# VectorE's five middle batches written out in place of its loop, in a fused attention and feed-forward layer

## The chip, the cores and the metric

The kernel runs on one core of one Trainium2 chip. The time is the device time of one execution in microseconds (us); the median of the runs is compared. The profile is one further execution, taken by the hardware profiler.

## The reference, cut to what matters

A pre-norm layer on X of shape (8 batches, 512 tokens, 256 channels):

```
x = x + attention(layernorm(x))   # 16 query heads, 4 key/value heads of 64; causal,
                                  # window of 64 keys plus the first 4 keys
x = x + ffn(layernorm(x))         # layer norm, W1 (1024x256) rounded to three values, + b1,
                                  # gelu, layer norm, W2 (256x1024) rounded likewise, + b2
```

The change touches only the attention part, which runs batch by batch.

## The kernel before, in words

Every engine runs its own instruction stream, and the streams meet at semaphores. One batch of attention is a body of 9 rounds (`ROUNDS`). A round handles two units (a unit is 60 queries of four key/value-sharing heads; the first and last ones of a sequence differ in size) and a few jobs, which are the larger matrix products: K, Q and V projections, O (the output projection), and X (the transposes of the normalised input of the next batch, at round 4). In a round TensorE (PE) makes the scores of two units (`scores_of`), the outputs of an earlier round (`outputs_of`, L1207), the first job, the transposes of probabilities of the round before (`transpose_probs`, L1186), and the other jobs.

VectorE (DVE) in the same round takes late jobs of the round before out of PSUM (`lo_part`), adds masks and finds row maxima of the two units (`mask_and_max`, L883, eight operations of 120x128 with an accumulator read each), takes reciprocals of row sums (L894, L896), makes the low part of the outputs (`y_lo_part`, L901), and in rounds 0 to 3 the statistics and the normalisation of the next batch's input (L909 to L925). ScalarE (ACT) takes the exponentials (L663) after DVE's maxima, copies the transposed probabilities out of PSUM (`pt_part`, L675), and makes high parts (L685). GpSimd (POOL) normalises probabilities (L563). SyncE (SP) issues the DMAs that move value rows (L474, L476).

`batch_ring` (L387) sets the order of the batches on each engine: `body(PRE)`, `body(FIRST)` for batch 0, a loop of B - 3 = 5 iterations of `body(MID)` for batches 1 to 5, `body(LATE)` for batch 6, `body(LAST)` for batch 7, then `drain()`. The two batches before the loop and the two behind it are written out on every engine; the loop's code stands once and is run five times. A phase is a batch's place in this order; `has(phase, rel)` says which work exists in it. Positions in semaphores come from `at(b, per_batch, offset)`, where b is (loop register, constant): in the loop they are register arithmetic, in the written-out batches constants. The tiles of `x_all` that DVE reads are addressed by the register too (`bass.ds(at(...), 1)`).

DVE alone passes `hint=True`, which puts a branch prefetch hint into its loop; PE, ACT, POOL and SP have the plain loop. The feed-forward part behind the ring has its own loop on each engine (`tile_loop`, L400), of (32 - 8) / 4 = 6 iterations with four token tiles each.

Of the kernel before, what the change touches and what calls it, by code (L numbers as in the profile page):

```python
# [48 lines left out]
def layer_kernel(nc, X, Wq, Wk, Wv, Wo, ln1_g, ln1_b, w1, b1, ln2_g, ln2_b, w2, b2, out):  # L49
    B, T, D = X.shape  # L50
# [18 lines left out]
    with ctx:  # L69
# [187 lines left out]
        PRE, FIRST, MID, LATE, LAST, DRAIN = range(6)  # L257
# [126 lines left out]

        ALL_UNITS = B * STEPS

        def batch_ring(eng, body, drain, after_pre=None, hint=False):  # L387
            body(PRE, (0, -1))
            if after_pre:
                after_pre()  # L390
            body(FIRST, (0, 0))
            with nc.Fori(0, B - 3, engines=[eng.engine], hint_back_edge=hint) as r:
                body(MID, (r, 1))
            body(LATE, (0, B - 2))
            body(LAST, (0, B - 1))
            drain()
# [7 lines left out]
        def tile_loop(eng, step, first, before_loop=None, behind_loop=None):  # L404
            for k in range(first, 3):
                step(0, k)
            if before_loop:
                before_loop()
            with eng.Fori(0, (NT - 8) // 4) as n:
                for k in range(3, 7):  # L410
                    step(n, k)
            if behind_loop:
                behind_loop()
            for k in range(NT - 5, NT + 3):
                step(0, k)
# [31 lines left out]
        def _(sp):  # L447
# [30 lines left out]
            def body(phase, b):  # L478
                for d in range(ROUNDS):
# [11 lines left out]
                    if phase == LAST and d == 4:  # L491
# [4 lines left out]
                        sp.dma_start(gain1[:, :], ln1_g.partition_broadcast(P)).then_inc(gain_loaded[0], 16)  # L496

            batch_ring(sp, body, lambda: None)

            with sp.Fori(0, B) as c:  # L500
# [8 lines left out]
        def _(pool):  # L509
# [68 lines left out]
            def drain():  # L578
                pool.wait_ge(gain_loaded[1], 16)
                pool.wait_ge(*job_done(LAST, (0, B - 1), "B", 3))  # L580

            batch_ring(pool, body, drain)

            def step(n, k):
# [15 lines left out]
        def _(act):  # L600
# [149 lines left out]
            def drain():  # L750
# [16 lines left out]
                transposed_hi(0, 0)  # L767

            batch_ring(act, body, drain)
            tile_loop(act, step, 3)  # L770

        @block.vector
        def _(dve):
# [191 lines left out]
            def scales_of(lo, hi):  # L965
                dve.wait_ge(f_pow_out, hi // NQ)
                dve.tensor_scalar(scale1[:, lo:hi], f_r1[:, lo:hi], winv[:, 0:1], None, ALU.mult).then_inc(scale1_ready, 1)
                dve.wait_ge(scale1_ready, 1 if lo == 0 else 2)
# [156 lines left out]
                moments_of(AFTER)  # L1125
                dve.wait_ge(mean1_ready, B)

            batch_ring(dve, body, drain, after_pre, hint=True)
            tile_loop(dve, step, 3, last_moments, lambda: scales_of(NT - NQ, NT))

# [264 lines left out]
```

## Time and profile before

| what | value |
|---|---|
| median of 3 runs | 644.95 us (644.9 to 645.61) |
| the profiled execution | 645.22 us |
| its span in the trace | 643.4 us |
| granted TensorE clock | full in all 40 slices (2.4 GHz) |
| busy, PE / DVE / ACT / POOL | 96% / 76% / 78% / 51% |
| DMA, mean over the span | 34 GB/s |

The span is what the trace covers; the execution's own time is 1.8 us longer. A busy share is the time in which an engine has an instruction in work; register arithmetic, waits and branches aren't counted. "Idle before" is the time an engine did nothing ahead of an instruction, with what ended it; "issue" means that nothing the profile shows ended it. The DMA queues of kind "instruction" carry program code. The ring takes the span up to about 480 us, the feed-forward part the rest.

### The profile page before, as it was taken

To read this page: it belongs to the slowest core of one execution; us is meant where nothing else is said; L and a number is where in the kernel's file an instruction comes from. 1 tells how busy PE (TensorE), PEld (TensorE's weight loads), DVE (VectorE), ACT (ScalarE), POOL (GpSimd) and SP (SyncE) were. 2 spreads that over 40 slices of the span, in tenths; PEclk is the share of its full clock that TensorE was granted. 3 is DMA by queue.
4 is the path that set the end of the run, shared out by engine and by line. 5 is a ranking of instruction groups with operands and counts; after the bars stand their busy time and mean duration, and the time that the engine had idled before them with its cause. 6 is when DMAs were issued, how large, how long until landed. Compare 5 with 4: busy or idle time off the path is not lost.

```text
span 643.4 us, 17216 instructions
## 1 busy us (share of the span) xinstructions
PE 620.8 (96%) x4936; PEld 526.2 (82%) x4936; DVE 489.2 (76%) x2463; ACT 503.8 (78%) x1629; POOL 326.3 (51%) x346
## 2 busy tenths in 40 slices
PE   7999999999999999999999989999898999999997
PEld 6867888788787888878888877878677999999886
DVE  7676677678767777776876767787768888888984
ACT  4679877877877786886877777768786999999894
POOL 2454443444444444444435344443336788788774
PEclk9999999999999999999999999999999999999999
DMA  7524010001001000100100010012000000000001
GB/s 205 202 77 139 7 33 23 2 9 46 0 5 33 17 0 20 35 0 5 34 16 4 19 36 2 6 36 92 1 2 9 26 33 24 24 31 26 25 25 42
DMA packets 23611, 21.99 MB, mean 34 GB/s; under 512 B 4928, under 2 KB 22800, under 8 KB 23568
## 3 DMA queue, kind: packets, MB, share of 16 engines
q1 hardware_dynamic: 22752, 19.90, 10.4%
q10 hardware_dynamic: 816, 1.57, 0.7%
q8 instruction: 20, 0.33, 0.2%
q14 instruction: 23, 0.19, 0.1%
HBM read 10.23 MB, written 4.19 MB: 22 GB/s over the span
## 4 chain that ended last, share of the span: by engine, by line
PE 84%; ACT 5%; DVE 5%; issue 3%; SPq 1%; POOL 1%; DMA 0%; DVEq 0%; ACTq 0%; POOLq 0%
PE ps_job L1156 13%; PE ps_job L1157 10%; PE ps_job L1158 10%; PE ps_score L1175 10%; PE ps_y L1207 9%; PE ps_pt L1186 8%; PE ps_z L1149 4%; PE ps_z L1150 4%; PE ps_o L1149 4%; PE ps_o L1150 4%; PE ps_th L1305 4%; ACT probs L663 3%; PE ps_job L1227 1%; SPq L474 1%; PE ps_tx L1324 1%
## 5 line engine op out<-in xcount | busy, mean ns | idle before, releaser
L663 ACT ACTIVATE probs<-probs,neg_max 120x128 f32<-120x128 f32 (+3 forms) x544 | 207.0, 383 | 105.9 <-DVE neg_max L883 105.8
L563 POOL TENSOR_TENSOR probs<-probs,row_rec 120x512 f32<-120x512 f32 (+1 forms) x144 | 137.0, 952 | 248.4 <-DVE row_rec L896 248.4
L663 ACT ACTIVATION_READ_ACCUMULATOR probs<-probs,neg_max 120x1 f32 (+2 forms) x544 | 102.5, 188 | 0.0
L883 DVE CUSTOM_DVE_ANT_0 probs<-ps_score,mask_block 120x128 f32<-120x128 f32 (+1 forms) x416 | 92.5, 281 | 9.6 <-issue 9.6
L588 POOL TENSOR_TENSOR q<-w_raw,gain 128x1024 f32<-128x1024 f32 x32 | 77.0, 2406 | 37.0 <-ACT w_raw L729 37.0
L1207 PE MATMUL ps_y<-pt,v_all 128*64 128x240 f32 (+3 forms) x576 | 71.3, 368 | 8.8 <-issue 5.5
L1156 PE MATMUL ps_job<-wo_hi,y_hi 128*128 128x256 f32 x256 | 77.9, 304 | 0.3 <-DVE x_all L860 0.3
L1175 PE MATMUL ps_score<-kb,q 64*120 64x128 f32 (+3 forms) x1088 | 77.8, 281 | 0.3 <-DVE q L832 0.3
L1175 PEld LDWEIGHTS ps_score<-kb,q 64*120 64x120 f32 (+2 forms) x1088 | 64.4, 180 | 15.0 <-issue 9.1
L1158 PE MATMUL ps_job<-wo_hi,y_lo 128*128 128x256 f32 x256 | 71.9, 281 | 0.0
L1157 PE MATMUL ps_job<-wo_lo,y_hi 128*128 128x256 f32 x256 | 71.8, 281 | 0.0
L1186 PE MATMUL ps_pt<-ident,probs 120*128 120x120 f32 (+3 forms) x544 | 67.8, 266 | 0.0
L1149 PE MATMUL ps_o<-t2T,y_hi 128*128 128x256 f32 x256 | 64.7, 291 | 0.6 <-DVE pt L1076 0.6
L1186 PEld LDWEIGHTS ps_pt<-ident,probs 120*128 120x128 f32 (+3 forms) x544 | 59.5, 136 | 4.4 <-POOL probs L563 0.2
L1150 PE MATMUL ps_o<-t2T,y_lo 128*128 128x256 f32 x256 | 62.0, 281 | 0.0
L1156 PEld LDWEIGHTS ps_job<-wo_hi,y_hi 128*128 128x128 f32 x256 | 48.3, 189 | 14.7 <-issue 14.2
L894 DVE TENSOR_SCALAR row_rec<-row_sum 128x4 f32<-128x4 f32 x144 | 30.8, 214 | 34.7 <-ACT probs L663 31.6
L1156 PE MATMUL ps_job<-xt_hi,wq_hi 128*128 128x512 f32 x128 | 56.0, 437 | 0.0
L1207 PEld LDWEIGHTS ps_y<-pt,v_all 128*64 128x64 f32 (+2 forms) x576 | 34.9, 136 | 25.6 <-issue 9.9
L1149 PE MATMUL ps_z<-t1T,fx_hi 128*128 128x512 f32 x128 | 51.2, 400 | 2.6 <-DVE fx_lo L1061 2.6
L1150 PE MATMUL ps_z<-t1T,fx_lo 128*128 128x512 f32 x128 | 50.8, 397 | 0.0
L1157 PE MATMUL ps_job<-xt_lo,wq_hi 128*128 128x512 f32 x128 | 50.7, 396 | 0.0
(154 smaller groups left out, 1565.0 us busy)
## 6 DMA issues: line engine op xcount, KB each, us to landing
x_all<-in_L_attn_X_dram SPq DMA_DIRECT2D x8, 512.0 KB, 3.5
out_dram<-pt SPq DMA_DIRECT2D x32, 128.0 KB, 1.7
w_raw<-in_L_ffn_w_dram SPq DMA_DIRECT2D x2, 1024.0 KB, 7.6
v_all<-v_st SPq DMA_DIRECT2D x16, 112.0 KB
st_wq<-in_L_attn_Wq_dram ACTq DMA_DIRECT2D x1, 1024.0 KB, 6.6
st_wo<-in_L_attn_Wo_dram SPq DMA_DIRECT2D x4, 256.0 KB, 4.2
v_all<-v_st SPq DMA_DIRECT2D x16, 64.0 KB
v_all<-v_all SPq DMA_DIRECT2D x56, 4.0 KB
```

The costliest lines, as they stand in the source:

```text
L563: pool.tensor_tensor(p, p, row_rec[0:un.rows, un.slot, 0:2 * un.groups].unsqueeze(2) .to_broadcast([un.rows, 2 * un.groups, un.keys]), ALU ...
L588: pool.tensor_tensor(hg(t), hid(t), gain2[:, :], ALU.mult).then_inc(hn_ready, 1)
L663: last = act.activation(p, p, ACT.Exp, scale=-1.0, bias=neg_max[0:un.rows, un.slot, 2 * r + g:2 * r + g + 1], accum_out=row_sum[0:un.rows, ...
L883: last = dve.tensor_tensor_reduce(probs[0:un.rows, u // 2 % 3, un.slot, group, 0:un.keys], ps_score[g][0:un.rows, col:col + un.keys], mask ...
L1149: pe.matmul(dst, a_hi, w, start=(first and i == 0), stop=False)
L1150: last = pe.matmul(dst, a_lo, w, start=False, stop=(final and i == n - 1))
L1156: pe.matmul(dst, s_hi, m_hi, start=(i == 0), stop=False)
L1157: pe.matmul(dst, s_hi, m_lo, start=False, stop=False)
L1158: last = pe.matmul(dst, s_lo, m_hi, start=False, stop=(i == n - 1))
L1175: last = pe.matmul(ps_score[g][0:un.rows, col:col + un.keys], query_rows(un, g, r), kb[HD * g:HD * g + HD, un.block, 0:un.keys], start=Tru ...
L1186: last = pe.transpose(ps_pt[0:un.keys, un.slot, col:col + un.rows], probs[0:un.rows, d % 3, un.slot, 2 * r + g, 0:un.keys], ident[0:un.row ...
L1207: last = pe.matmul(ps_y[g * HD:(g + 1) * HD, col:col + un.cols], values(un, g), pt[0:un.keys, un.slot, g * un.cols:(g + 1) * un.cols], sta ...
```

## The change

On DVE, the loop over the batches 1 to 5 is replaced by five written-out calls of `body(MID)`, each with its batch number as a constant. The parameter `hint` goes, since only DVE used it. All other engines keep their loops, and the work, its order and the semaphores' counts stay as they are on every engine.

```
-        def batch_ring(eng, body, drain, after_pre=None, hint=False):
+        def batch_ring(eng, body, drain, after_pre=None, written_out=False):
             body(PRE, (0, -1))
             if after_pre:
                 after_pre()
             body(FIRST, (0, 0))
-            with nc.Fori(0, B - 3, engines=[eng.engine], hint_back_edge=hint) as r:
-                body(MID, (r, 1))
+            if written_out:
+                for n in range(1, B - 2):
+                    body(MID, (0, n))
+            else:
+                with nc.Fori(0, B - 3, engines=[eng.engine]) as r:
+                    body(MID, (r, 1))
             body(LATE, (0, B - 2))
...
-            batch_ring(dve, body, drain, after_pre, hint=True)
+            batch_ring(dve, body, drain, after_pre, written_out=True)
```

## Rows read from the trace of the kernel before

**Rows 1.** The page: busy time by engine, and the chain that ended last.

```profile
PE 620.8 (96%) x4936; PEld 526.2 (82%) x4936; DVE 489.2 (76%) x2463; ACT 503.8 (78%) x1629; POOL 326.3 (51%) x346
...
PE 84%; ACT 5%; DVE 5%; issue 3%; SPq 1%; POOL 1%; DMA 0%; DVEq 0%; ACTq 0%; POOLq 0%
```

**Rows 2.** Busy time in stretches from X job to X job: start:end, length, each engine.

```profile
160.35:215.80 55.45, 55.34 (x466) 45.73 (x465) 41.27 (x267) 42.52 (x169) 24.83 (x30) 1.00 0.06 16
...
271.27:326.77 55.50, 55.39 (x467) 45.76 (x465) 41.28 (x267) 42.52 (x168) 24.84 (x30) 1.00 0.06 16
326.77:383.92 57.15, 55.52 (x466) 45.85 (x465) 40.91 (x267) 44.11 (x174) 24.79 (x30) 1.00 0.06 17
```

**Rows 3.** The chain, 160.35 to 215.8 us by line; then two X jobs from the whole chain.

```profile
by line: PE ps_job L1156 20.3%; PE ps_job L1157 17.0%; PE ps_job L1158 16.9%; PE ps_score L1175 16.4%; PE ps_y L1207 15.1%; PE ps_pt L1186 12.7%; PE ps_job L1227 1.6%; issue 0.2%
...
326.77 0.88 PE ps_job L1227 x8
...
383.92 0.88 PE ps_job L1227 x8
```

**Rows 4.** Waits in 160.35 to 215.8 us: us in total, times, longest.

```profile
ACT probs L663 <- DVE neg_max L883: 12.9, 9, 2.7
...
DVE probs L883 <- issue: 2.0, 4, 0.7
...
DVE x_all L860 <- issue: 0.5, 1, 0.5
```

**Rows 5.** DVE's timeline at the loop's entry and at its first back edge.

```profile
75.21 0.42 DVE L860 TENSOR_TENSOR x_all<-x_all,ps_job 128x256 f32 x1 [0.26 <-issue]
...
131.40 0.42 DVE L860 TENSOR_TENSOR x_all<-x_all,ps_job 128x256 f32 x1 [0.54 <-issue]
...
132.60 0.22 DVE L883 CUSTOM_DVE_ANT_0 probs<-ps_score,mask_causal 128x66 f32<-128x66 f32 x1 [0.45 <-issue]
```

**Rows 6.** DMA queues in 127:361, all of them; then instruction packets of 374:377, 377:480, 40:74.

```profile
q1 hardware_dynamic: 4932, 3.60, 5.7%
...
q14 instruction: 2, 0.02, 1.6%
...
q14 instruction: 7, 0.06, 0.2%
...
q14 instruction: 3, 0.02, 0.2%
```

**Rows 7.** DVE's timeline in round 3 of batch 6.

```profile
374.01 0.08 DVE L883 DVE_READ_ACCUMULATOR2_ANT neg_max<- 120x1 f32 x1
376.30 0.29 DVE L883 CUSTOM_DVE_ANT_0 probs<-ps_score,mask_block 120x128 f32<-120x128 f32 x1 [2.21 <-issue]
```

**Rows 8.** ACT's and PE's timelines behind it.

```profile
376.63 0.40 ACT L663 ACTIVATE probs<-probs,neg_max 120x128 f32<-120x128 f32 x1 [1.79 <-DVE neg_max L883]
...
379.40 0.95 ACT L675 ACTIVATE pt<-ps_pt 128x960 f32<-128x960 f32 x1
...
380.45 1.03 PE L1207 MATMUL ps_y<-pt,v_all 128*64 128x240 f32 x8 [1.63 <-ACT pt L675]
```

**Rows 9.** The same places one batch earlier: ACT, then PE.

```profile
322.12 0.95 ACT L675 ACTIVATE pt<-ps_pt 128x960 f32<-128x960 f32 x1
...
323.31 1.03 PE L1207 MATMUL ps_y<-pt,v_all 128*64 128x240 f32 x8
```

**Rows 10.** DVE's waits for issue in 377:480, and in 40:74 us.

```profile
DVE kt L830 <- issue: 0.7, 1, 0.7
...
DVE kt L830 <- issue: 0.5, 1, 0.5
```

**Rows 11.** SP's longest value move, PE behind it in batch 1, and PE's instruction queue beside it (96:97.7).

```profile
L474 SPq DMA_DIRECT2D v_all<-v_st x158: 536/597/1533, 39.8 to 439.2; - x158
...
101.44 1.03 PE L1207 MATMUL ps_y<-pt,v_all 128*64 128x240 f32 x8 [0.56 <-DMA v_all<-v_all]
...
q8 instruction: 1, 0.02, 5.8%
```

**Rows 12.** DVE and POOL at the exit of the feed-forward loop.

```profile
606.78 2.39 DVE L967 TENSOR_SCALAR scale<-f_r,winv 128x4 f32<-128x4 f32 x1
...
606.75 2.39 POOL L588 TENSOR_TENSOR q<-w_raw,gain 128x1024 f32<-128x1024 f32 x1 [1.06 <-ACT w_raw L729]
```

## The prediction

> **What bounds the kernel now.** I read the page first. TensorE is busy for 96% of the span and makes up 84% of the chain that ended last; VectorE is busy for 76% and makes up 5% of that chain [rows 1]. So a change that touches only DVE's instruction stream can pay only where DVE makes PE wait. The next question is where that is, and the batches have to be looked at one by one. The X job, which comes once in a batch, at round 4, marks them. The chain shows it at 326.77 and at 383.92 us [rows 3], and I cut the span at all of its positions. From X to X a batch of the loop takes 55.45 to 55.50 us, of which PE is busy 55.34 to 55.39 [rows 2]. In one of them the chain is PE from end to end, with 0.2% for issue and no row of DVE, ACT or POOL [rows 3]. The stretch that holds the exit of DVE's loop is longer: 57.15 us, with the same count of PE's instructions give or take one [rows 2]. That is 1.65 us more than the stretch ahead of it.
>
> DVE's timeline says what lies in these 1.65 us. In round 3 of batch 6, the first batch behind the loop, DVE stops between two operations of one mask step, for 2.21 us, and no semaphore that the profile knows ends this [rows 7]. In the code there is no wait at this place: `mask_and_max` waits at its beginning alone, and the stop is in its second half. What is left is that the instruction wasn't there. The instruction queues fit: from 127 to 361 us none of them moved anything (the only queue with packets is the data queue), and two packets on q14 fall within 374 to 377 us [rows 6]. I read this as follows. While it loops, DVE runs from code that it holds. Batch 6 begins in the last piece of that, and at that piece's end the next one has to be fetched on demand.
>
> The stop goes through to PE. ACT waits 1.79 us for the maxima, then finishes its exponentials and copies pt from 379.40 to 380.35, and PE stands 1.63 us at L1207 until this is done [rows 8]. One batch earlier the same copy ends at 322.12 + 0.95 = 323.07 and PE begins at 323.31 without a stop [rows 9]: PE had 0.24 us to spare.
>
> **The change part by part.**
>
> *The stop behind the loop.* Written out, DVE's code runs on in one line from its start to the feed-forward loop, and the place where batch 6 begins is no longer a special one. I take the stop as gone, and PE as back at the pace of the batches before: 57.15 - 55.50 = 1.65 us [rows 2]. The bounds are near to each other. PE's own stop is 1.63 us [rows 8], and with the shortest batch as the measure it is 1.70. PE can't win the whole 2.21 us of DVE's stop, because from 376.63 on ACT is the one that paces PE. What is late next is nothing new: with ACT's copy 1.65 us or more earlier, PE has its 0.2 us to spare as in the batches of the loop. Behind this point all five engines wait only for each other and for small DMAs that follow them, so the whole rest moves forward by the same amount. Gain: 1.65 us.
>
> *The four taken back edges and the hints.* DVE stands 0.54 us ahead of L860 at the first back edge, where at the loop's entry, in straight code, it stands 0.26 us [rows 5]. So a back edge costs DVE about 0.3 us. None of that reaches PE, whose chain has no DVE in it [rows 3]: what hides it is that DVE is busy for 41 us out of 55 [rows 2]. Gain: 0. Without that cover it would be 4 x 0.3 = 1.2 us.
>
> The Trainium skill (Runtime: NRT & Kernel Launch, section "Instruction fetch mechanics") holds that a taken branch to a target outside the two pages at hand must fetch that page before it goes on, which speaks for written-out code; by it each of four back edges would stop DVE. The trace differs: no code is moved while the loop runs [rows 6].
>
> *Register arithmetic.* The semaphore positions and x_all tiles of five batches become constants. The profile doesn't count this arithmetic; its upper bound is DVE's idle time with no releaser, 2.0 + 0.5 us in a batch [rows 4]. ACT waits 12.9 us in a batch for DVE's maxima [rows 4], so ACT may start a little earlier, but PE has only 55.45 - 55.34 = 0.11 us left to win in a batch [rows 2]. Between 0 and 5 x 0.11 = 0.55 us; I take 0, since the chain names no DVE there.
>
> *Code to be fetched.* Now four more batches of DVE's code have to be brought in while PE, ACT, POOL and SP loop. The nearest rows are the written-out stretches of this kernel. q14 has 7 packets in 377 to 480 us and 3 in 40 to 74 us [rows 6], all engines that use it together, thus under 4 in 55 us. I estimate that 2 to 3 of these in a batch are DVE's, the engine with the most instructions behind PE: 8 to 12 new packets. Do the seams between them cost time? In 377 to 480 us DVE has one wait for issue, of 0.7 us, and in 40 to 74 us one of 0.5 us, both ahead of the K copy L830, where the code waits for the job's product [rows 10]. So a seam in straight code costs 0 by the nearest rows and 2.21 us by the one that was missed [rows 7]. I take 0: the same straight code, on the same engine, of the same density. For the load on the DMA engines I take 0 too. The worst that shows beside a fetch is one value move of SP that took 1.53 us where the median is 0.60, after which PE stood 0.56 us [rows 11]; but this was beside a packet of PE's own queue, twice as large, which the changed kernel doesn't add.
>
> **The sum**, against the profiled execution: 645.22 - 1.65 = 643.57 us. The median of the runs is 0.27 us lower than this execution, hence 644.95 - 1.65 = **643.30 us**, 0.26% less. A measurement of this kernel can tell about 0.2% from no change, which is 1.29 us; the forecast clears that by 0.36 us only.
>
> **The rivals.**
>
> *The stop moves instead of going* (0.24). Code behind the ring now lies otherwise against the pieces in which it is fetched, and the feed-forward loop is still a loop. If a demand fetch like that of [rows 7] falls behind its exit, DVE stops there for up to 2.2 us, in a part where the chain goes through DVE. Today nothing of that shows: the one long operation at that exit, 2.39 us for 128x4 elements, runs beside a GpSimd operation of the same length [rows 12] and looks like those two holding each other up. Or the fetches, all together, cost a good part of the gain. The time: 644.95 - 1.65 + 0.4 to 2.0, so 643.7 to 645.3 us; within 0.2% for nearly all of it.
>
> *Each seam stops DVE* (0.12). The mechanism is that of [rows 7], at two seams at least in each of four more batches. Round 3 has shown that 2.21 us of DVE cost PE 1.65. That makes 8 x 1.65 = 13.2 us, less 1.65: 656.5 us, slower. It decides from 1.65 / 8 = 0.2 us for a seam on, and from (1.65 + 1.29) / 8 = 0.37 us it can be measured. Against it stand 10 packets of straight code with no such stop [rows 6, 10]. For it: in the loop PE has 0.24 us to spare at round 3 [rows 9], so any real stop there is paid.
>
> *More is won* (0.04). If DVE's quicker steps do reach PE, it takes up the 0.55 us above, and the 0.56 us of batch 1 [rows 11], should SP start its moves earlier: 643.30 - 1.11 = 642.2 us. By the Trainium skill's rule on branches (same page and section) the gain would be larger than this.
>
> *DVE's stop stays and the change does nothing* is part of the first rival: should the 2.21 us come from something that isn't code, it is still there in round 3 of batch 6, and the time is 644.95 us.
>
> **How the numbers follow.** The forecast has 0.60. The range takes in its bounds and most of the first and last rival: down to 642.4 (two thirds of the further gain) and up to 645.3; left out are the slow rival and the edges. Faster by over 0.2%: 0.60 + 0.04 = 0.64; within 0.2%: 0.24; slower: 0.12.
>
> **What would show it.** Right: the stretch from the X job at about 327 us to the next one is 55.5 us, DVE has no issue wait over 0.8 us in it, and the five before it stay at 55.4 to 55.5 us; q14 has some 8 to 12 packets between 127 and 361 us, none with a DVE stop behind it. DVE's waits for issue ahead of L860 and L883 in the middle batches shrink. The register step is wrong if those batches get shorter. The forecast is wrong if DVE shows waits for issue of 0.4 us or more at several places in batches 1 to 5, or if the feed-forward part, from the last round of batch 7 on, isn't as long as before.

## The result and the profile after

The changed kernel takes 642.48 us (median of six runs, 642.27 to 642.62), against 645.29 us for six runs of the kernel before beside it. The ratio is 0.9951 (95% interval 0.9941 to 0.9961): faster by 0.49%, where 0.26% was forecast. (The ratios here are estimated from runs side by side; the quotient of the two medians is 0.9956.) Its profiled execution took 642.56 us, 2.66 us less than that of before, and its span is 640.8 against 643.4 us. Of the kernel before, 19 further executions on one chip took 644.73 to 644.93 us at the full granted clock and 645.12 to 646.42 us at 0.994 to 0.997 of it; what is explained below is the difference of the two profiled executions, both at the full clock.

The page of after, busy time by engine and the chain that ended last:

```profile
PE 620.2 (97%) x4936; PEld 525.7 (82%) x4936; DVE 487.2 (76%) x2463; ACT 502.4 (78%) x1629; POOL 326.0 (51%) x346
...
PE 87%; DVE 4%; ACT 3%; issue 3%; SPq 1%; POOL 1%; DMA 0%; DVEq 0%; ACTq 0%; POOLq 0%
...
L887 DVE CUSTOM_DVE_ANT_0 probs<-ps_score,mask_block 120x128 f32<-120x128 f32 (+1 forms) x416 | 92.8, 282 | 0.0
```

PE's part in the chain rises from 84 to 87%, and ACT's and DVE's fall [rows 1]. The same 2463 operations of DVE run. The mask step has no idle time left ahead of it, where it had waited for the issue of instructions [rows 4].

The stretches from X job to X job, after; the columns are those of [rows 2]:

```profile
47.37:104.70 57.33, 56.32 (x474) 46.59 (x474) 41.51 (x271) 46.71 (x186) 24.47 (x29) 1.00 0.20 58
104.70:159.97 55.27, 55.27 (x466) 45.65 (x465) 41.00 (x267) 41.89 (x166) 24.79 (x30) 1.00 0.07 18
159.97:215.25 55.28, 55.28 (x466) 45.66 (x465) 40.94 (x267) 42.28 (x168) 24.78 (x31) 1.00 0.06 16
215.25:270.79 55.54, 55.34 (x466) 45.74 (x465) 41.05 (x267) 42.39 (x169) 24.80 (x31) 1.00 0.06 16
270.79:326.06 55.27, 55.27 (x466) 45.65 (x465) 40.87 (x267) 42.18 (x168) 24.78 (x30) 1.00 0.06 16
326.06:381.34 55.28, 55.28 (x466) 45.66 (x465) 40.73 (x267) 44.02 (x174) 24.79 (x31) 1.00 0.06 17
381.34:640.80 259.46, 246.69 (x1851) 216.71 (x1849) 207.26 (x671) 215.64 (x517) 158.50 (x139) 1.00 0.08 25
```

The first and the last of these stretches before:

```profile
47.37:104.90 57.53, 56.31 (x474) 46.59 (x474) 41.76 (x271) 46.92 (x187) 24.54 (x29) 1.00 0.20 58
...
383.92:643.40 259.48, 246.79 (x1851) 216.80 (x1849) 207.46 (x671) 215.67 (x517) 158.61 (x139) 1.00 0.08 25
```

This gives the 2.6 us of span one by one. The stretch with the loop's exit falls from 57.15 to 55.28 us: 1.87 us. Three middle batches fall from 55.45 to 55.50 us [rows 2] to 55.27 or 55.28: about 0.2 us each, 0.6 in all. One middle batch is 0.07 us longer. The first stretch gives 0.20 us. The part behind the last X job is equal to 0.02 us. So the forecast stop of 1.65 us has gone, and some 0.9 us more: 0.22 in the same stretch, the rest in batches that the prediction had put down as untouched.

In a middle batch PE is busy for 55.34 of 55.45 us before [rows 2] and for all of the 55.27 us after. So 0.11 us of the gain was idle time of PE, and the rest was time that the profile called busy. The start of two groups of PE shows where both lie. PE of after, one batch ahead of the old exit:

```profile
321.83 0.83 PE L1179 MATMUL ps_score<-kb,q 64*96 64x92 f32 x12
...
322.60 1.03 PE L1211 MATMUL ps_y<-pt,v_all 128*64 128x240 f32 x8
```

and the scores at the same place before, whose ps_y stands in [rows 9] at 323.31:

```profile
322.36 0.83 PE L1175 MATMUL ps_score<-kb,q 64*96 64x92 f32 x12
```

From the scores to ps_y it is 0.95 us before and 0.77 after: 0.18 us less, the whole gain of a middle batch. The idle 0.11 us are here too: the scores end at 322.36 + 0.83 = 323.19, and ps_y starts at 323.31. ps_y starts 0.25 us behind the end of ACT's pt copy in the kernel after too:

```profile
321.40 0.95 ACT L679 ACTIVATE pt<-ps_pt 128x960 f32<-128x960 f32 x1
```

321.40 + 0.95 = 322.35 us, then PE at 322.60. Before it was 0.24 us [rows 9]. In one middle batch of after the profile itself puts down a wait of 0.20 us for pt at this place. ACT, then PE:

```profile
266.13 0.95 ACT L679 ACTIVATE pt<-ps_pt 128x960 f32<-128x960 f32 x1
```

```profile
267.32 1.03 PE L1211 MATMUL ps_y<-pt,v_all 128*64 128x240 f32 x8 [0.20 <-ACT pt L679]
```

266.13 + 0.95 = 267.08, and again PE starts 0.24 us later. So 0.24 us is what lies between the end of the copy and PE's start when PE is waiting for it, and not time to spare: in the kernel before, PE waited for pt in every middle batch, by about 0.18 us. The profile has 0.11 us of it as idle, with no releaser named, and counts the rest as busy, since the ends of matmuls in it are modelled. In the kernel after, pt comes just in time, with nothing to spare.

DVE's work between the K copy of round 1 and round 2 tells where the 0.18 us come from. Before, DVE, with the X job at 215.80:

```profile
252.29 0.69 DVE L830 COPY kt<-ps_job 128x512 f32<-128x512 f32 x1 [0.64 <-PE ps_job L1158]
...
253.95 0.46 DVE L894 TENSOR_SCALAR row_rec<-row_sum 128x4 f32<-128x4 f32 x1 [0.29 <-ACT probs L663]
...
254.60 0.43 DVE L867 BATCH_NORM_STATS2 x_stats<-x_all 128x6 f32 x1
```

and POOL beside it:

```profile
253.35 1.04 POOL L563 TENSOR_TENSOR probs<-probs,row_rec 120x512 f32<-120x512 f32 x1 [4.39 <-DVE row_rec L896]
```

After, DVE, with the X job at 215.25:

```profile
251.60 0.69 DVE L834 COPY kt<-ps_job 128x512 f32<-128x512 f32 x1 [0.34 <-issue]
...
253.57 0.17 DVE L898 TENSOR_SCALAR row_rec<-row_sum 128x4 f32<-128x4 f32 x1 [0.60 <-ACT probs L667]
...
253.87 0.42 DVE L871 BATCH_NORM_STATS2 x_stats<-x_all 128x6 f32<-128x256 f32 x1
```

and POOL of after:

```profile
252.65 1.04 POOL L567 TENSOR_TENSOR probs<-probs,row_rec 120x512 f32<-120x512 f32 x1 [4.16 <-DVE row_rec L900]
```

The K copy stands 36.49 us behind X before and 36.35 after, 0.14 us earlier. Behind it DVE makes the factor that releases POOL's multiply, which starts 37.55 and 37.40 us behind X: 0.15 earlier. DVE's row_rec then ends just behind the end of that multiply in both kernels (254.41 behind 254.39, and 253.74 behind 253.69), whenever it started: it took 0.46 us in the one and 0.17 in the other. The statistics follow at 38.80 and 38.62: 0.18 earlier. The masks of round 2, ACT's exponentials and pt in round 3 have the same shift, and the end of it is PE's ps_y in round 4.

In the stretch that got longer, 215.25 to 270.79, DVE of after has pauses between two operations of a mask step, this one the clearest:

```profile
261.77 0.29 DVE L887 CUSTOM_DVE_ANT_0 probs<-ps_score,mask_block 120x128 f32<-120x128 f32 x1
...
262.18 0.08 DVE L887 DVE_READ_ACCUMULATOR2_ANT neg_max<- 120x1 f32 x1
```

261.77 + 0.29 = 262.06 us, and the next operation only starts at 262.18, where it otherwise starts before the one ahead has ended (next row of the same view: 262.24 for the mask, 262.46 for its maximum, 0.22 apart; here 0.41). Behind it is PE's wait of 0.20 us shown above, at 267.32. From 262 to 263.5 us one packet passes on q14, the instruction queue; from 127 to 361 us there are ten:

```profile
q14 instruction: 10, 0.08, 0.1%
...
q14 instruction: 1, 0.01, 1.4%
```

I read this as a seam between two pieces of straight code that lies in a mask step: 0.2 us of DVE here, 0.26 us of the batch (55.54 against 55.28). Two runs described below fit. In filler_written, with the same instructions, the pause is at the same operation (its mask at 261.35, the maximum at 261.74), and that batch takes 55.40 us where its others take 55.14 or 55.15; in registers_kept, whose code is shifted by a few instructions, the same operation has no pause (261.84, then 262.06), and the batch takes 55.27 us. That it is the crossing itself that costs is argued from the place, not shown. The other middle batches, which have their share of the ten packets, pay nothing that shows.

In the first stretch, DVE copies v_st 0.22 us earlier (start 89.26, before 89.48), SP's moves follow, and PE waits 0.33 us for the value tile where it waited 0.56 [rows 11]:

```profile
101.23 1.03 PE L1211 MATMUL ps_y<-pt,v_all 128*64 128x240 f32 x8 [0.33 <-DMA v_all<-v_all]
```

### The profile page after: what moved, and what is told of

Its sections match the earlier page's. It is cut to its first block, busy times and chain, and to the rows that moved or that the text cites. A ratio compares the mean times of both kernels' runs of the same rounds, so it can differ in the third digit from the quotient of the medians.

```text
span 640.8 us, 16860 instructions
## 1 busy us (share of the span) xinstructions
PE 620.2 (97%) x4936; PEld 525.7 (82%) x4936; DVE 487.2 (76%) x2463; ACT 502.4 (78%) x1629; POOL 326.0 (51%) x346
## 4 chain that ended last, share of the span: by engine, by line
PE 87%; DVE 4%; ACT 3%; issue 3%; SPq 1%; POOL 1%; DMA 0%; DVEq 0%; ACTq 0%; POOLq 0%
PE ps_job L1160 13%; PE ps_job L1161 11%; PE ps_job L1162 11%; PE ps_score L1179 10%; PE ps_y L1211 10%; PE ps_pt L1190 8%; PE ps_z L1153 4%; PE ps_z L1154 4%; PE ps_o L1153 4%; PE ps_o L1154 4%; PE ps_th L1309 4%; ACT probs L667 2%; PE ps_job L1231 1%; SPq L478 1%; PE ps_tx L1328 1%
## 5 line engine op out<-in xcount | busy, mean ns | idle before, releaser
L898 DVE TENSOR_SCALAR row_rec<-row_sum 128x4 f32<-128x4 f32 x144 | 28.0, 195 | 39.5 <-ACT probs L667 38.0
```

## Experiments: the stop behind the loop

Times are medians; each ratio is to the kernel before on the same chip. Every kernel here computes the whole reference; some do extra work beside it. The theory under test is the prediction's: code that isn't there when DVE comes to it, at a fixed place behind the exit. The rivals are that the stop belongs to the hint or the exit itself, or to the work of batch 6.

**The loop without its hint.** The edit to the kernel before:

```diff
-            batch_ring(dve, body, drain, after_pre, hint=True)
+            batch_ring(dve, body, drain, after_pre, hint=False)
```

646.05 against 645.46 us, ratio 1.0012 [1.0003, 1.0022]. Two stretches and the one behind the exit; DVE at its first back edge; the instruction queue in 127 to 361 us:

```profile
104.49:160.80 56.31, 55.47 (x466) 45.80 (x465) 41.01 (x267) 42.35 (x169) 24.85 (x30) 1.00 0.07 19
...
329.10:384.42 55.32, 55.32 (x466) 45.67 (x465) 40.90 (x267) 44.02 (x173) 24.79 (x30) 1.00 0.06 17
```

```profile
133.61 0.42 DVE L860 TENSOR_TENSOR x_all<-x_all,ps_job 128x256 f32 x1 [3.16 <-issue]
```

```profile
q14 instruction: 21, 0.17, 0.2%
```

The stop at the exit is gone, though the loop and all of its code are still there. In its place DVE stops at each of four back edges, for 2.9 to 3.2 us, and the middle batches take 56.05 to 56.31 us. The hint therefore trades four stops for one, and the stop at the exit belongs to the hint as much as to the loop. Without the stop the exit stretch takes 55.32 us, in a kernel that still loops; it took 57.15 with it and 55.28 written out. So the stop costs 1.83 to 1.87 us, all that this stretch won, and not only the 1.65 us by which it was longer than a middle batch. The Trainium skill (Runtime: NRT & Kernel Launch, "Instruction fetch mechanics") has it that a taken branch whose target isn't in the two pages at hand forces a fetch of that page before execution goes on. Without the hint this trace agrees (3.16 us, 21 packets); with it the trace shows 0.54 us at the back edge [rows 5] and no packet [rows 6].

**The loop one batch shorter, the fifth batch written out.** In `batch_ring`, for DVE:

```diff
+                with nc.Fori(0, B - 4, engines=[eng.engine], hint_back_edge=True) as r:
+                    body(MID, (r, 1))
+                body(MID, (0, B - 3))
```

> DVE loops over batches 1 to 4 with its hint and has batch 5 written out. Theory A (the stop comes where the code behind the loop begins to be missing, at a fixed distance from the loop's end): the stop of 2.2 us moves one batch forward, into round 3 of batch 5, at about 319 us, and costs PE 1.6 to 1.9 us there; batch 6 has none. The time is within 0.4 us of the kernel before. Theory B (the stop belongs to batch 6 itself, to a job or a wait that comes there for the first time): it stays at about 374 us.

645.3 against 645.46 us, ratio 1.0003 [0.9991, 1.0014]. DVE, then the stretch that now holds the exit:

```profile
320.74 0.29 DVE L888 CUSTOM_DVE_ANT_0 probs<-ps_score,mask_block 120x128 f32<-120x128 f32 x1 [2.54 <-issue]
```

```profile
270.94:328.50 57.56, 55.58 (x467) 45.80 (x465) 40.95 (x267) 42.49 (x169) 24.80 (x30) 1.00 0.06 16
```

The stop moves with the exit, by one batch. It isn't bound to batch 6 or to its work. Here it costs 57.56 - 55.28 = 2.28 us.

**The code shifted.** To the kernel before, 40 or 28 one-column operations of DVE ahead of the ring, which do nothing for the result but move the code behind them:

```diff
         gate = sb("gate", [P, 48])
+        filler = sb("filler", [P, 40])
...
             def after_pre():
+                for i in range(40):
+                    dve.memset(filler[:, i:i + 1], 0.0)
```

> The kernel before, with 40 small memsets more on DVE behind the PRE phase, ahead of batch 0 (some 2.4 us of DVE, of which PE may see a part at the start). Theory A (the stop stands at the end of a piece of code of fixed place): all code behind is shifted by 40 instructions, so the stop comes 40 instructions earlier in batch 6, in round 2 or at the end of round 1, still 2.2 us long, and its cost to PE is what that place has to spare, thus not the same 1.65 us. Theory B (the stop belongs to the operation at which it stands): it stays at the mask step of round 3.

643.02 us in its one run, against 645.46. DVE of padded_40 at the place to which the missing code should have moved; q14 in 364 to 366 us; its exit stretch:

```profile
364.98 0.42 DVE L868 BATCH_NORM_STATS2 x_stats<-x_all 128x6 f32<-128x256 f32 x1
365.32 0.73 DVE L910 BATCH_NORM_STATS2 stats<-x_all 128x6 f32<-128x256 f32 x2
...
366.59 0.42 DVE L836 COPY v_st<-ps_job 128x256 f32<-128x256 f32 x1
366.95 0.29 DVE L884 CUSTOM_DVE_ANT_0 probs<-ps_score,mask_block 120x128 f32<-120x128 f32 x1
```

```profile
q14 instruction: 1, 0.01, 1.7%
```

```profile
326.28:381.60 55.32, 55.32 (x466) 45.81 (x465) 40.94 (x267) 43.95 (x173) 24.77 (x30) 1.00 0.06 17
```

A packet is fetched behind the exit, and DVE never stops; the statistics and copies ahead of this place are 1.9 us of work in a row (364.98 to 366.95), so that code that comes late by less than this needn't show. With 28 operations the same place should come back into a mask step:

> The kernel before with 28 memsets more on DVE behind PRE. With 40, the code that was missing behind the loop began just ahead of round 2's mask step, where two microseconds of statistics were queued in front of it, and no stop was left. Theory A (the stop is the missing code, and its price is what work is queued in front of it): with 28 it begins inside round 2's mask step, at about 368.2 us, where little is queued: DVE stops there for about 2.2 us and PE loses 1 to 1.9 us in the stretch, which is 56.4 to 57.3 us long; the time is 0.5 us or less under the kernel before. Theory B (any shift takes the stop away): the stretch is 55.3 us and the time 643.0.

643.35 against 645.87 us, ratio 0.9966 [0.9954, 0.9979]. DVE, and two stretches of padded_28:

```profile
367.33 0.06 DVE L776 MEMSET gate<- 128x1 f32 x1
369.83 0.29 DVE L884 CUSTOM_DVE_ANT_0 probs<-ps_score,mask_block 120x128 f32<-120x128 f32 x1 [2.44 <-issue]
```

```profile
159.75:215.11 55.36, 55.17 (x466) 45.64 (x465) 41.26 (x267) 42.52 (x169) 24.84 (x30) 1.00 0.06 16
...
325.87:382.68 56.81, 55.25 (x467) 45.73 (x465) 41.18 (x267) 44.11 (x174) 24.80 (x30) 1.00 0.06 17
```

The stop of 2.44 us is at the place that was told ahead, round 2's mask step. It makes this stretch 56.81 - 55.36 = 1.45 us longer than a middle batch of the same kernel; against the 55.15 us that a written-out batch takes with such a tensor (filler_written, below) it is 1.66 us. The pair shows that the stop is a fetch at a fixed place in the code, and that its price depends on what is queued ahead of that place: 0 in the one, 1.45 to 1.66 us in the other. The time as a whole was lower than told, because the middle batches and the end ran faster; that is the effect of the tensor `filler`, below.

## Experiments: the middle batches

The theory, formed on the profile of after: code that takes its tiles and semaphore values from registers delays DVE between round 1's K copy and round 2, and PE pays for it at round 4. The rivals are the back edge with its hint, and something that makes PE itself slower or faster.

**Every batch written out, in a loop of one trip.** It was meant to keep the arithmetic in registers without the back edge:

```diff
-                for n in range(1, B - 2):
-                    body(MID, (0, n))
+                for n in range(B - 3):
+                    with nc.Fori(0, 1, engines=[eng.engine]) as r:
+                        body(MID, (r, n + 1))
```

> DVE's five middle batches are written out, but each stands in a loop of one trip, so that positions and tiles still come from a register and no back edge is taken. Theory A (two separate gains: 1.65 us from the stop behind the loop, and about 0.17 us in a batch from register arithmetic in front of the K copy and in round 2): the stop is gone, but the stretches from X to X are 55.45 us as in the kernel before, not 55.27; the time is 1.7 us under the kernel before and 0.9 us over the changed one. Theory B (the 0.17 us come from the straight code or the back edges, not from the arithmetic): the stretches are 55.27 us and the time is that of the changed kernel.

642.51 us, ratio 0.9957 [0.9941, 0.9974]; all five stretches take 55.27 or 55.28 us. By the built programs DVE executes 101 register operations here, 96 after and 396 before, of which 96 are those of the feed-forward loop: with one trip the arithmetic had been folded. So this run can't tell whether the arithmetic costs anything. It does show that five branches that are not taken cost nothing that can be seen.

**Two batches in a trip.** A first half of a trip has the registers of the loop and no back edge ahead of it:

```diff
+                with nc.Fori(0, B - 4, 2, engines=[eng.engine], hint_back_edge=True) as r:
+                    body(MID, (r, 1))
+                    body(MID, (r, 2))
+                body(MID, (0, B - 3))
```

> DVE loops twice over two written-out batches each (batches 1 and 2, 3 and 4), with positions from the loop's register; batch 5 is written out with constants. Inside a trip the code runs straight on, with the register arithmetic still there. Theory A (the 0.17 us a batch come from the register arithmetic): the stretch from X to X that lies inside a trip, 104.5 to 160, is 55.45 us as in the kernel before. Theory B (they come from straight code): it is 55.27 us. At the one taken back edge the two-batch loop is longer than what DVE seems to hold, so a stop of up to 3 us may show there in either theory.

643.04 against 645.87 us, ratio 0.9961 [0.9947, 0.9975]:

```profile
104.70:160.15 55.45, 55.36 (x466) 45.75 (x465) 41.34 (x267) 42.38 (x168) 24.84 (x31) 1.00 0.07 19
160.15:215.75 55.60, 55.43 (x466) 45.84 (x465) 41.29 (x267) 42.50 (x169) 24.84 (x31) 1.00 0.06 16
```

The first stretch lies inside a trip and has no branch in it. It takes 55.45 us, as in the loop, and not 55.27. The second holds the one taken back edge and takes 0.15 us more; in the kernel before, each middle stretch holds one and takes 55.45 to 55.50. So the 0.2 us of a middle batch belong to code with registers, and not to the branch or the hint.

The kernel before says the same by itself. Its batch 6 is written out with constants. Round 1's K copy of batch 5, with the X job at 271.27, and that of batch 6, with X at 326.77:

```profile
307.80 0.69 DVE L830 COPY kt<-ps_job 128x512 f32<-128x512 f32 x1
...
363.13 0.69 DVE L830 COPY kt<-ps_job 128x512 f32<-128x512 f32 x1 [0.34 <-issue]
```

It stands 36.53 us behind X where the code has registers and 36.36 where it has constants, the same as in the kernel after (36.35). In last_written, whose batch 5 has constants too, it is 36.52 in batch 4 and 36.36 in batch 5. So the registers' cost isn't in the exit stretch, whose round 1 was free of them before the change as well.

**DVE's K copy made late, by operations beside a wait.** To show that the way from DVE's K copy in round 1 to PE is the one that counts, six memsets were put ahead of it in the kernel after, and ahead of round 6's K copy as the control:

```diff
+                        if phase == MID and i == 1:
+                            for c in range(6):
+                                dve.memset(filler[:, 6 * b[1] - c - 1:6 * b[1] - c], 0.0)
                     ins = dve.tensor_copy(kt[:, 0:T], ps[:, :])
```

> The changed kernel with six small memsets on DVE ahead of the K copy of round 1, in the five middle batches alone: 0.1 to 0.36 us of DVE in each, in place of the 0.13 us by which the loop's register arithmetic delayed this copy. Theory A (DVE, POOL and ACT from this copy to PE's wait for pt in round 4 are a chain without slack): each middle stretch grows from 55.27 by what the copy is late, to 55.35 to 55.6 us, and the time by 0.4 to 1.8 us. Theory B (PE alone paces the middle batches): the stretches stay at 55.27 us and the time at 642.5.

> The control for it: the same six memsets ahead of the K copy of round 6. Theory A: the chain that PE waits for starts in round 1, so these are hidden, and the stretches stay at 55.27 us and the time at that of the changed kernel. If DVE had no slack anywhere, they grow as in the run beside it.

640.62 us, ratio 0.9921 [0.9904, 0.9937], and 640.95 us, ratio 0.993 [0.9913, 0.9947]: both faster than the kernel after, where slower or equal was expected. One stretch of each, late_k_copy:

```profile
159.71:214.87 55.16, 55.16 (x467) 45.64 (x465) 40.94 (x273) 42.32 (x169) 24.79 (x30) 1.00 0.06 16
```

and late_k_round6:

```profile
104.15:159.28 55.13, 55.13 (x466) 45.63 (x465) 40.81 (x273) 42.27 (x168) 24.75 (x30) 1.00 0.06 19
```

Two things had gone otherwise than planned. The memsets ran while DVE waited in any case, and the copy was only 0.05 us later behind X than in late_k_round6; PE's batch was 0.03 us longer. And both kernels were faster by the same large amount, which had to come from what they share: a tensor of 120 bytes in each partition, allocated right behind `gate`. That tensor was then tried alone, in both kernels.

**The tensor alone**, unused, in the kernel after (filler_written) and in the kernel before (filler_loop):

```diff
         gate = sb("gate", [P, 48])
+        filler = sb("filler", [P, 30])
```

> The changed kernel with an unused tensor of 120 bytes a partition behind the tensor gate, and nothing else: all later tensors lie 120 bytes further on. Both runs with that tensor and six memsets were faster than the changed kernel, though work was added. Theory L (the layout did it: PE's matmuls run 1 to 2 ns closer to each other): the middle stretches are 55.13 us, the part behind the last X job is 255.6 us in place of 256.5, the time is 640.8 us. Theory M (the memsets did it, by shifting DVE against POOL): 55.27 us, 256.5 us and 642.5 us, as in the changed kernel.

> The same unused tensor in the kernel before, with DVE's loop. Theory L: PE's pace falls by the same 0.14 us a batch, but the wait for pt in round 4 takes some of it back, so the middle stretches are 55.3 to 55.4 us; the part behind the last X job falls by 0.9 us, the stop of 2.2 us in round 3 of batch 6 stays; the time is 643.5 to 644.5 us. The ratio of written out to loop at this layout is then about 0.995, as without the tensor. Theory M: all as in the kernel before.

641.11 us, ratio 0.993 [0.9914, 0.9947], and 644.39 us, ratio 0.9976 [0.9967, 0.9986], both beside 645.98. filler_written:

```profile
159.79:214.94 55.15, 55.15 (x466) 45.64 (x465) 40.85 (x267) 42.30 (x168) 24.73 (x30) 1.00 0.06 16
...
380.67:639.20 258.53, 245.64 (x1852) 215.93 (x1849) 207.40 (x671) 215.48 (x517) 157.94 (x139) 1.00 0.08 25
```

filler_loop, in whose profiled execution the granted clock was 0.97 in the exit stretch, so that only its middle batches are read:

```profile
104.45:159.82 55.37, 55.18 (x467) 45.63 (x465) 41.25 (x267) 42.48 (x169) 24.79 (x30) 1.00 0.06 18
```

An unused tensor saves 0.13 us in a middle batch and 0.93 us behind the last X job, with the same instructions. (The expectation's 256.5 and 255.6 us count from a mark some 3 us later; the difference is the same.) This explains the absolute times of late_k_copy, late_k_round6 and padded_28. With the tensor in both, the written-out kernel still takes 0.22 us less in a middle batch (55.15 against 55.37), and the ratio of the two ratios is 0.993 / 0.9976 = 0.9954, within the interval of the change without it (0.9951, from 0.9941 to 0.9961).

**The K copy made late by linked operations**, against filler_written, which has the same tensor. Each memset now belongs to DVE's own chain of signals:

```diff
+                        if phase == MID and i == 1:
+                            for c in range(2):
+                                link(dve.memset(filler[:, 2 * b[1] + c:2 * b[1] + c + 1], 0.0))
```

The control has `i == 0`, the K copy of round 6.

> The changed kernel with the unused tensor and, in the five middle batches, two memsets ahead of the K copy of round 1, each with a wait for it, so that they can't run beside the wait for the job: the copy is 0.2 to 0.3 us later. (With six memsets without waits it was only 0.05 us later, and the stretches grew by 0.03 us against the control.) Theory A (chain without slack from this copy to PE's wait in round 4): the middle stretches grow by 0.15 to 0.35 us over those of the run filler_written, the time by 0.7 to 1.7 us. Theory B (PE alone paces): no growth.

> The control: the same two linked memsets ahead of the K copy of round 6. Theory A: hidden, the middle stretches are those of filler_written. If DVE had no slack anywhere they grow by 0.2 to 0.3 us.

641.72 us, ratio 0.9941 [0.9924, 0.9957], and 640.6 us, ratio 0.9919 [0.9902, 0.9935]. linked_k_copy, DVE at the copy, with the X job at 104.37, and that stretch:

```profile
140.67 0.18 DVE L837 MEMSET filler<- 128x1 f32 x2
140.89 0.69 DVE L838 COPY kt<-ps_job 128x512 f32<-128x512 f32 x1
```

```profile
104.37:159.76 55.39, 55.23 (x466) 45.73 (x465) 41.08 (x269) 42.28 (x169) 24.77 (x30) 1.00 0.06 18
```

linked_k_round6:

```profile
270.15:325.29 55.14, 55.14 (x467) 45.64 (x465) 41.10 (x269) 42.35 (x168) 24.79 (x30) 1.00 0.06 16
```

In the first, the K copy of round 1 is 0.25 us later than in filler_written, the masks of round 2 0.24 later, and the batch 0.24 us longer (55.39 against 55.15). In the control round 6's copy is 0.25 us later too, and the batch is 0.01 us shorter to 0.05 longer. So between these two places DVE's time counts in full at the one and hardly at all at the other, with the same busy shares. That also gives back, in the written-out kernel, just what the loop's registers cost: 55.37 us in filler_loop.

## Why the prediction was right in direction and wrong in size

- **The stop behind the loop** (1.65 us): the mechanism was right, the size low. DVE's 2.21 us and PE's 1.63 us are gone. The reading of it, code that wasn't there when batch 6 came to the end of what DVE held, holds in padded_40 and padded_28. It gave 1.87 us. The term took the pace of the batches before, 55.50 us, as what is left without the stop; those batches held a wait of their own, which batch 6 doesn't have. What the prediction lacked besides is the hint's part: without the hint there is no stop at the exit.
- **Taken back edges and hints** (0): borne out by two_by_two, whose stretch without a back edge is as long as the loop's.
- **Register arithmetic** ("Between 0 and 5 x 0.11 = 0.55 us; I take 0"): this is the step that failed, by its bound as well as by its value. Code with registers cost 0.17 to 0.23 us in each of the four stretches from 104.90 to 326.77 us, 0.77 in all, and 0.20 more in batch 1. The prediction's own sign, that this step is wrong if those batches get shorter, came true. The bound came from PE's idle time, 55.45 - 55.34, but the profile counts part of a short wait inside a pipelined group as busy. The reason behind the value was the sentence "PE had 0.24 us to spare" [rows 9]. Those 0.24 us are the delay from the copy's end to PE's start while PE waits. What made them look like slack is that behind the stop this distance is only 380.45 - 380.35 = 0.10 us [rows 8]. That place lies outside PE's own loop, the middle batches lie inside it. Where the stop lies in batch 5 (last_written), the distance is 325.04 - 324.80 = 0.24 us, after a wait of 1.64 us: the place decides it, and not the wait's length. That PE's waits being computed in registers inside its loop is the reason is argued, not shown. What did show the wait in the kernel before was the distance of 0.95 us between the starts of the scores and of ps_y, and what showed its source was the K copy, late in batch 5 and not in batch 6. Which of the loop's register instructions cost the time wasn't isolated; the runs show it for all of them together.
- **Code to be fetched**: the count was right, 10 packets for 8 to 12 told. Its cost was taken as 0. Of the five stretches from 104.70 to 381.34 us one paid 0.26 us, argued to be a seam, the others nothing that shows. The waits in [rows 10] stood ahead of a K copy, where DVE has a pause anyway; a seam inside a mask step had no row in the kernel before except the one that was missed.
- **Batch 1**: 0.20 us, 0.23 of PE's wait for the value tile and a little given back. The prediction had named it in the rival "more is won" and left it out of the sum.
- **The rivals.** "The stop moves" didn't come: the part behind the last X job is 259.46 against 259.48 us. "Each seam stops DVE" came at a tenth of its size at most: 0.2 us of DVE at one place, if that is a seam, and not 2.21 us at eight. "More is won", at 0.04, forecast 642.2 us and was the nearest, and both of its reasons took part: DVE's quicker steps with more than its 0.55 us, batch 1 with 0.20 of its 0.56. The range's lower end of 642.4 us doesn't follow from "two thirds of the further gain": 643.30 less two thirds of 1.11 is 642.56.

In the profiled execution the sum should have been 1.87 for the stop, 0.77 for the registers in four middle stretches, 0.20 for batch 1 and 0.02 behind the last X job, less 0.26 for the one slow place: 2.60 us, the difference of the spans. The 0.77 counts the slow batch as if it took 55.28 us.

## What to carry to other kernels

A share of PE near 100% doesn't show that PE is the only bound. Compare the distance between the starts of two groups with the group's own time, in the kernel as it is, before putting an engine beside it down as covered. Where a trace holds a looped and a written-out batch, compare the place of the same operation in both. A loop's cost can sit at its back edge, behind its exit, or in the code with registers of every trip; cut the span at a marker that comes once in a trip and read all three apart. When an experiment adds a tensor, run the tensor alone as well: here its position was worth as much as half of the change.

## What the runs showed that was not expected

- **The place of the tensors.** 120 bytes per partition in front of most of them make the same instruction stream faster by 1.4 us of 642.5 (filler_written against after, whose ratios to the kernel before are 0.993 and 0.9951), and by 1.6 of 646 in the looped kernel. 112 bytes (padded_28) did it too: 55.36 us in a middle batch. 160 bytes (padded_40) did not: its middle batches are as long as before, 55.50 us. Why is open; no run here moved one tensor at a time. The fastest kernels here all have this tensor and the written-out loop: 640.6 us (linked_k_round6), 640.62 (late_k_copy), 640.95 (late_k_round6) and 641.11 (filler_written, which adds nothing else). Their ratios to the kernel before, 0.9919 to 0.993, have intervals that overlap, and all four beat the kernel after.
- **The hint** moves a stop of 2.9 to 3.2 us at each back edge to one of 2.2 to 2.5 us behind the exit.
- **A missed fetch can be free.** It cost 1.87 us behind 120x128 mask operations in the kernel before, 2.28 in last_written, 1.45 to 1.66 in padded_28, and nothing in padded_40 behind statistics and copies.
- **DVE and POOL end together.** DVE's 128x4 operation was released 0.44 us ahead of the end of POOL's 120x512 multiply in the one kernel and 0.12 us ahead in the other, and ended 0.02 to 0.05 us behind it in both. What was released early there gained nothing.
